# Graph attention passes: the order of weighing, summing and score work behind the softmax

**Profiler page.** How to read it: one execution, slowest core, us unless ns; L and a number is a source line. 1 busy time by engine, 2 the same in 40 slices (tenths; PEclk the granted TensorE clock), 3 DMA queues, 4 the chain that set the end, 5 groups by cost and what they waited for, 6 DMA issues and landing times. The chain is left out here.

```text
span 8992.7 us, 104018 instructions
## 1 busy us (share of the span) xinstructions
PE 5006.9 (56%) x23458; PEld 4340.7 (48%) x23458; DVE 3703.8 (41%) x10658; ACT 2355.1 (26%) x4784; POOL 6516.9 (72%) x6803
## 2 busy tenths in 40 slices
PE   2444444446444444444666666666676666666666
PEld 1344443445444344443555555555455555555553
DVE  3000000002000000003677777777787777777778
ACT  4444444442000000002322222222222222222222
POOL 4777777773777777776677777777657777777776
PEclk7556555557655655566777777777787777777777
DMA  5333333336343334334677767666547666766673
GB/s 164 119 120 120 120 120 120 120 118 202 120 120 116 120 120 120 120 118 132 204 218 216 217 214 216 216 214 217 183 143 216 215 216 216 217 214 217 215 217 108
DMA packets 687095, 1510.06 MB, mean 168 GB/s; under 512 B 191268, under 2 KB 387584, under 8 KB 666612
## 3 DMA queue, kind: packets, MB, share of 16 engines
q0 software_dynamic: 260288, 643.14, 24.9%
q10 hardware_dynamic: 148448, 480.69, 15.2%
q1 hardware_dynamic: 277844, 380.19, 13.9%
HBM read 1291.15 MB, written 212.31 MB: 167 GB/s over the span
## 5 line engine op out<-in xcount | busy, mean ns | idle before, releaser
L1528 POOL DMA_INDIRECT conv_kv<-key_value,conv_src x3320 | 3195.0, 962 | 1102.1 <-issue 977.9
L795 POOL DMA_INDIRECT second_msg<-sage_hidden_projected,second_src x1564 | 1475.7, 944 | 599.8 <-issue 476.4
L795 POOL DMA_INDIRECT first_msg<-sage_in,first_src x1564 | 1475.6, 943 | 501.0 <-issue 475.1
L1766 PE MATMUL conv_ps_sums<-conv_kv,conv_sel 128*128 128x136 f32 x6640 | 1350.3, 358 | 661.7 <-DVE sums L1678 620.5
L1766 PEld LDWEIGHTS conv_ps_sums<-conv_kv,conv_sel 128*128 128x128 f32 x6640 | 1159.4, 251 | 818.5 <-DVE sums L1678 650.7
L1751 PE MATMUL conv_ps_query<-query_table,conv_selT 128*128 x6640 | 1337.6, 366 | 221.9 <-issue 136.1
L922 PE MATMUL first_ps_sums<-first_msg,first_sel 128*128 x3328 | 820.3, 430 | 1028.4 <-ACTq L821 992.9
L1751 PEld LDWEIGHTS conv_ps_query<-query_table,conv_selT 128*128 128x128 f32 x6640 | 1190.8, 266 | 308.0 <-issue 301.2
L922 PE MATMUL second_ps_sums<-second_msg,second_sel 128*128 x3328 | 761.8, 420 | 1028.8 <-ACTq L821 1028.7
L1845 ACT ACTIVATE conv_selT<-conv_place,minus_partition 128x512 f32<-128x512 f32 x830 | 599.1, 722 | 2775.4 <-DVE conv_qwe L1570 2620.1
L922 PEld LDWEIGHTS first_ps_sums<-first_msg,first_sel 128*128 128x128 f32 x3328 | 722.2, 321 | 1136.2 <-issue 1136.2
(11 more groups left out here) (255 smaller groups left out, 3850.1 us busy)
## 6 DMA issues: line engine op xcount, KB each, us to landing
conv_place<-place_rows SPq DMA_DIRECT2D x416, 512.0 KB
conv_sel<-selections ACTq DMA_DIRECT2D x414, 512.0 KB, 5.0
selections<-first_sel ACTq DMA_DIRECT2D x52, 2048.0 KB, 7.0
second_sel<-selections ACTq DMA_DIRECT2D x104, 1024.0 KB, 7.5
conv_kv<-key_value,conv_src POOLq DMA_INDIRECT x3320, 3.0
first_msg<-sage_in,first_src POOLq DMA_INDIRECT x1564, 2.5
second_msg<-sage_hidden_projected,second_src POOLq DMA_INDIRECT x1564, 2.5
conv_pen<-run_penalties SPq DMA_DIRECT2D x416, 48.5 KB
```

What stands on the lines that cost most here:

```text
L795: pool.indirect_dma_start(msg[:, j * MW:j * MW + D], None, table, bass.IndirectOffsetOnAxis(ap=src[:, b, j:j + 1], axis=0)).then_inc(gathe ...
L1528: pool.indirect_dma_start(kv[:, h * CH + j, :], None, t.kv_d, bass.IndirectOffsetOnAxis(ap=src[:, h, j:j + 1], axis=0)).then_inc(gathered[ ...
L1766: last = pe.matmul(sums_of(h, step), sel[:, k % SELG, step % GR, :], kv[:, h * CH + step, DEN:2 * D], start=True, stop=True)
```

**Timings so far.**

| what | value |
|---|---|
| median of three runs | 8990.2 us |
| profiled execution: time, span | 8994.48 us, 8992.7 us |
| PE busy | 5006.9 us (56%) |
| DVE busy | 3703.8 us (41%) |
| ACT busy | 2355.1 us (26%) |
| POOL (GpSimd) busy | 6516.9 us (72%) |
| gathers of the attention layers (POOL L1528) | x3320, 3195.0 us busy, 1102.1 us idle before them |
| weighings (DVE L1583) | x830, 527.5 us busy, 695 ns each |
| additions (DVE L1678) | x3320, 970.7 us busy |
| products of queries and keys (DVE L1555) | x830, 569.6 us busy |

**Reference program.**

```python
h = relu(x @ W_in + b_in)
for l in range(2):
    q, k, v = (h @ Wq + bq), (h @ Wk + bk), (h @ Wv + bv)      # 4 heads of 32
    e = edge_attr @ We
    alpha = einsum('ehc,ehc->eh', q[tgt], k[src] + e) / sqrt(32)
    ex = exp(alpha - segment_max(alpha, tgt)[tgt])
    a = ex / segment_sum(ex, tgt)[tgt]
    out = segment_sum((v[src] + e) * a, tgt)
    h = relu(batchnorm(beta * skip(h) + (1 - beta) * out)) + h
```

**Patch.** In `softmax` on VectorE, the register load of the block numbers and `fill(1)` no longer stand ahead of `facm`; `fill(2)` no longer stands ahead of the exponentials' copy; `rescale` is computed later, in `rescaled`. After the exponentials come weighings 0 and 1, then the register load, `fill(2)`, the rescaling and weighings 2 and 3. The other four weighings go between additions in every pass, as three to seven did in the last pass alone before (LEAD was 3, is 4). On TensorE the factors' matmul goes ahead of the exponentials' transpose, and three pairs of sums go ahead of the queries of group 3.

```diff
-LEAD = 3
+LEAD = 4
 def rescaled(b, at):
+    m = mark(dve.tensor_scalar(rescale[:, :], psFac, 1.0, None, ALU.add))
+    need(m)
     ...
 def softmax(b, fill):
     ...
     dve.tensor_copy(fromleft[:, 0:1], fromleft[:, CH:CH + 1])
-    at = blocks_of(b, 0)
-    fill(1)
     dve.wait_ge(fac_exp, c + 1)
     dve.scalar_tensor_tensor(facm[:, :], heads, fac[:, 0:1], heads, ALU.mult,
                              ALU.subtract).then_inc(fac_ready, 1)
-    fill(2)
+    fill(1)
     dve.wait_ge(expo_turned, c + 1)
     ...
     dve.tensor_copy(mine[:, :, DEN:DEN + HEADS], p)
-    dve.tensor_tensor(mine[:, :, DEN + HEADS:D], p, bc(wd[:, h, 0, :], 2, [P, CH, HEADS]), ALU.mult)
-    m = mark(dve.tensor_scalar(rescale[:, :], psFac, 1.0, None, ALU.add))
+    m = mark(dve.tensor_tensor(mine[:, :, DEN + HEADS:D], p, bc(wd[:, h, 0, :], 2, [P, CH, HEADS]), ALU.mult))
     need(m)
-    dve.sem_inc(wd_used, 1)
-    return at
 # stages, VectorE
-    at = softmax(b, fill)
+    softmax(b, fill)
     weigh(b, 0)
+    dve.sem_inc(wd_used, 1)
+    weigh(b, 1)
+    at = blocks_of(b, 0)
+    fill(2)
     before[0] = rescaled(b, at)
-    lead = groups(b) if a is not None else LEAD
-    for k in range(1, lead):
+    lead = LEAD
+    for k in range(2, lead):
         weigh(b, k)
 # stages, TensorE
+    pe.wait_ge(fac_ready, c + 1)
+    pe.sem_inc(go_t, 1)
+    pe.matmul(psFac, node[:, :], facm[:, :], start=True, stop=True)
     pe.wait_ge(expo_ready, c + 1)
     pe.sem_inc(go_t, 1)
-    pe.transpose(psExp, expo[:, :], t.ident[0:HR, 0:HR])
-    pe.wait_ge(fac_ready, c + 1)
-    pe.sem_inc(go_t, 1)
-    pe.matmul(psFac, node[:, :], facm[:, :], start=True, stop=True).then_inc(expo_turned, 1)
-    for k, _, _, pairs in slots_of(a, b):
+    pe.transpose(psExp, expo[:, :], t.ident[0:HR, 0:HR]).then_inc(expo_turned, 1)
+    sums(b, 0, BANKS)
+    for k, _, _, (lo, hi) in slots_of(a, b):
         ...
-        sums(b, *pairs)
+        sums(b, max(lo, BANKS), hi)
```

**Estimate beforehand.** GpSimd's gathers were taken as the bound, 3320 times 1.25 us, about 4150 us, unchanged by the reordering; only the two layer ends would give 2 to 4 us. Forecast 8987 us, range 8970 to 9001 us.

**Outcome.** The kernel needs nearly the same time, 0.2% more.

| | before | after |
|---|---|---|
| median of 33 runs each | 8987.81 us | 9006.52 us |
| lowest to highest | 8983.18 to 8993.91 us | 8995.47 to 9014.23 us |
| profiled execution: time, span | 8994.48 us, 8992.7 us | 9008.81 us, 9007.0 us |
| gathers, busy | 3195.0 us | 3212.5 us |
| weighings, busy | 527.5 us | 551.4 us |

The ratio is 1.002, with a 95% interval of 1.0015 to 1.0026: 18.7 us slower. The other 4.4 us lie in no trace that was kept.

A forecast was written before the change was run, and what follows sets the result against it.

The forecast's parts named there:

- what bounds the kernel: Where the change acts: GpSimd's 3320 gathers at 1.25 us, about 4150 us, set the time; VectorE's gain becomes waiting.
- the ring of gathered rows: `conv_kv` between GpSimd and TensorE: never full; the 108 gaps of 0.30 us put down to TensorE's sums are no stall.
- the end of each layer: After the last gather: register load moved behind two weighings, products reached up to 1 us sooner; two layers give 2 to 4 us.
- the size of the lengthened gathers: GpSimd: gathers longer than the median sum to 54 us; some might move by 10 us either way.
- a new overlap: Changed work beside the gathers: might move some of the 54 us over the median by 10 us either way.
- case for a slower kernel: Bunched sums and queries or weighings between additions cost 0.3 us per chunk, 31 us, ending at 9021 us; chance 0.04.

**Why the prediction was wrong.**

The kernel became 18.7 us slower, 9006.5 against 8987.8 us, by a ratio of 1.002 (1.0015 to 1.0026). The prediction had 8987 us, with 8970 to 9001 us as its range.

**The main cause.** GpSimd issues 3320 gathers without a pause in the two attention layers and sets their time; a gather takes 0.946 us, unless it is caught by a weighing on VectorE, a multiplication with both inputs in SBUF. Then it is held until that weighing ends, and takes up to 0.5 us longer. The change cut the eight weighings of a pass, which stood as one and seven with only the rescaling between them, into six pieces: two, two, and four single ones between additions. Each piece can catch a gather anew: before, 158 gathers were caught, in 98 of 104 chunks, 0.32 us each on the mean (50.4 us); after, 281 were (87 and 102 at the two pairs, 92 at single ones), 0.24 us each (67.5 us). The time that gathers took over 0.946 us rose from 54.3 to 71.8 us. That is 17.5 us, all of it in the gathers' own durations; their gaps did not change. The earlier ends of the two layers gave 3.4 us back, which leaves 14.1 of the 14.3 us between the two profiled spans; the medians are 4.4 us further apart, and no trace shows where.

**What shows it.** With the weighings' factors read from PSUM in place of SBUF, and nothing else changed, the lengthening fell to 8.0 us in the kernel after and to 2.8 us in the kernel before. The two then took 8936.2 and 8939.2 us, so that the changed order costs nothing that could be measured once a weighing has one SBUF input. With only the last four weighings put between additions, and TensorE's order as before, the old kernel went from 8987.4 to 9011.9 us and its gathers to 78.3 us over. With all eight weighings in one run, and the rest of the change kept, the new one took 8962.3 us, and its gathers 24.7 us over. In all six kernels the profiled time less this lengthening is the same within 4.3 us: 8940.2 (8994.48 - 54.3) before, 8937.0 (9008.81 - 71.8) after, and 8938.0, 8938.3, 8938.4 and 8935.9 us in the four experiments.

**Why pieces cost more than one run.** In one run the weighings start every 0.60 us, so two of them take 1.20 us, and gathers come every 1.25 us. The first gather that is caught is let go when a weighing ends, and every later one comes two weighings on, at nearly the same place between them, where it isn't held. The remaining 0.05 us seem to be taken up by the weighings: with all eight in one run, 219 of 720 steps between weighings were about 0.65 us in place of 0.60, and with factors from PSUM none was over 0.62. So an unbroken run of this pitch costs its entry, whatever its length, and VectorE pays a few hundredths of a microsecond, which costs nothing here. A break of 0.3 us inside the run, as the rescaling made before, shifts the weighings against the gathers and lets a second one be caught. The lock step is read from the traces; no run tried weighings of another length.

**Right: what bounds the kernel.** The prediction said that the gathers set the time and that what VectorE gains in a pass it spends waiting for the next gather. VectorE's wait for gathers rose from 475.1 to 649.7 us. But the gathers' own time was taken as fixed, and it was not.

**Right: the ring of gathered rows is never full.** The prediction said that GpSimd never waits for room. Its gaps in front of gathers stayed at 0.30 us each, those put down to TensorE's sums too (108 before, 109 after).

**Right: the end of each layer.** It promised 2 to 4 us for the two layers. The traces show 1.7 us at the first layer's end and 1.7 at the second's, 3.4 us. The 1.35 us of idle time for the register load ahead of `facm` are gone there; the wait for TensorE ahead of the exponentials' copy grew from 0.74 to 1.06 us.

**Wrong: the size of the lengthened gathers.** The prediction did see that gathers summed to 54 us over their median, but allowed 10 us either way for "a new overlap", with nothing in its forecast of 8987 us, and without looking at what lengthened them. That was the step that failed: the term it put at 0 with 10 us either way measured 17.5 us. The trace of before held the answer: one pass shows gathers of 1.37 and 1.18 us at the head of the weighings and 0.94 us beside the rest of them. A diff that cuts them into six pieces had to be priced by entries: before, the catches at the head cost 50.4 us in 104 chunks, 0.48 us a chunk, and four more pieces could not be taken as free. They cost 44.8 us more behind the head, while the head itself fell by 26.8 us. The prediction's case for a slower kernel had named lengthened gathers, at 0.3 us a chunk, and gave a time over 0.2% slower a chance of 0.04; it measured 17.5 / 104, which is 0.17 us.

**A page that bears on it.** The Trainium skill, page "SBUF — State Buffer", section "Who interferes with whom", says that a VectorE instruction with two SBUF inputs contends with a GpSimd instruction that reads SBUF, since its second input comes through the shared read interface; section "SBUF: two separate sides" says that the later of the two waits for the whole of the other. By that rule factors in PSUM end the conflict, and the runs agree (54.3 to 2.8 us). That these gathers count as such GpSimd instructions is what the runs show. A gather that is caught does wait until the weighing ends. But neither waits for the whole of the other in every case here: with all eight weighings in one run a gather from 7004.53 to 7005.48 us overlapped the first of them, begun at 7004.88, by 0.60 us and still took 0.95 us, the later gathers overlapped weighings from end to end at 0.95 us, and VectorE gave way by only 0.05 us. Here the traces decide.

**What to carry to other kernels.**

Where GpSimd issues gathers without a pause and sets the time, look for VectorE instructions with two SBUF inputs beside them, and compare the gathers' mean with their median: the difference is their price (16 ns of 962 before, 54 us in all). Move one input of such an instruction to PSUM where it is there anyway; in this kernel that brought 48 us. Where that can't be done, keep such instructions in one unbroken run: here that brought 25 us, since the entry costs and the length does not. This was seen with two weighings (1.20 us) just under the distance from one gather to the next (1.25 us), and not tried with other lengths. Reordering the engine that waits gains little and can disturb the one that is waited for.

**What the runs showed of the hardware that was not expected.**

- A gather is open to being caught at one moment only, about 0.13 us behind its start. If this moment lies from 0.16 us behind a weighing's start to that weighing's end, the gather is held to that end and needs another 0.82 us; otherwise it takes 0.946 us. The two numbers 0.13 and 0.16 are fitted to the traces. With them, the duration of every gather beside a weighing comes out within 0.025 us, but for 4 of 453 before, 1 of 858 after, 3 of 725 with the last four weighings between additions, and 1 of 499 with all eight in one run. What the gather does at this moment no trace shows. With all eight in one run, gathers that started anywhere from 0.6 to 1.0 us behind the copy of the exponentials were all followed by one that started at 2.33 us, and those that started from 1.2 to 1.6 us by one at 2.93 us.
- Two engines that share something for a short part of each instruction fall in step by themselves: over the rest of the run, 3.5 to 7 us behind the copy, the time over the median was -0.2 us in all 104 chunks of the kernel before.
- Products of queries and keys and additions, with one input in PSUM and one in SBUF, lengthened no gather (-0.3 us between 7 and 12 us behind the copy in the kernel before, where they are dense).
- Smaller instructions with two SBUF inputs seem to catch gathers too. In the kernel before, 52 of the 210 lengthened gathers lie away from the weighings; 45 of these lie beside an addition, scan or maximum of 128x128 elements (0.28 to 0.42 us) with two inputs in SBUF, in the next pass's work ahead of the exponentials. They cost under 0.1 us each on the mean, and with factors from PSUM 39 of the 41 gathers still lengthened in the old order, and 33 of 39 in the new, start in the same part of the pass. No run took these away.
